# A recommendation tower on one core: the first layer's weights loaded and split later, through the activation buffers

## The chip, the cores and the metric

The kernel runs on one core of one Trainium2 chip. The time is the device time of one execution in microseconds (us), lower is better. Six things work side by side and meet through semaphores: TensorE (PE, with PEld for its weight loads), VectorE (DVE), ScalarE (ACT), GpSimd (POOL), SyncE (SP) and the 16 DMA engines.

## What is computed

A recommendation model's top part for 2048 samples. For each sample 27 rows of 128 numbers are looked up in 27 tables, all 351 dot products of pairs of these rows are formed, 16 dense features are put behind them, and a tower of three layers follows. In the reference, cut to what matters:

```python
e = jnp.stack([tbl_0[ids[:, 0]], ..., tbl_26[ids[:, 26]]], axis=1)      # 2048 x 27 x 128
dots = jnp.einsum('bnd,bmd->bnm', e, e)                                 # pairs below the diagonal
h = jnp.concatenate([z, dense_ctx], axis=1)                             # 2048 x 367
h = jnp.maximum(h @ W_top1 + b_top1, 0.0)                               # 367 x 512
h = jnp.maximum(h @ W_top2 + b_top2, 0.0)                               # 512 x 256
y = h @ W_top3                                                          # 256 x 1
```

## The kernel before

**Chunks and half-steps.** The samples are taken in 8 chunks of 256. A chunk goes through two half-steps in which PE does a written order of events: gathers, lookup units and grams; from chunk 2 on the three layers of an earlier chunk lie in between. `half_order` (L123) makes this order by giving each event a place between 0 and 1 and sorting. PE, ACT and DVE all walk the same list, each doing its share of an event, so an event's place in the list is its place in the queue of each engine.

**Two ways to look up.** 17 of the 27 tables are read by POOL: one indirect DMA for each table and half chunk (L445), 272 in all, in 5 groups of 4, 4, 3, 3 and 3 tables for each half chunk. PE transposes the rows of a group (L475), ACT copies them from PSUM into `emb` (L598), and only the transpose frees the group's buffer: the gathers of group n+5 wait for the transposes of group n. Counted from 0, groups 0 to 4 belong to the first half of chunk 0 and groups 5 to 9 to its second half, so the first 34 gathers have free buffers or early ones, and the 35th (the first of group 10) waits for the transposes of group 5.

The other 10 tables have 1000 rows and stay in SBUF. A lookup in them is a matrix product with one-hot columns. A unit is two one-hot tiles made by DVE (L735) and four matmuls (L490); a table takes 4 units, a chunk 40. The one-hot ring has 4 buffers, so DVE can be at most 4 units ahead of PE (`unit_free`, L731).

**Exactness by splitting.** Tables and w1 are held as a rounded part and a rest: ACT writes the rounded copy (`table_hi`, L690; `w1_hi`, L699) and DVE the difference (`table_lo`, L742; `w1_lo`, L780). The chunk's z is split the same way (L612, L749).

**The start.** SP loads the ten tables (512 KB each, two DMAs) into a ring of 4 stages that lies in `emb[1]`, which is idle then (L282); table k may be loaded when table k-4 is split (L379). w1 (367 x 512 floats, 0.75 MB, six DMAs, L371) is loaded into `emb[1]` behind the stages, after tables 0 and 1 and ahead of table 2. ACT rounds tables 0 and 1, then all of w1, and then table k+2 at the end of table k's units (L694 to L708). DVE does table 0 with its 4 units, table 1 with its 4 units, then the rests of w1, then tables 2 to 9 with theirs (L775 to L785). PE's list of this stretch, `first_order` (L118), has the five gathers of the first half chunk at 0.05 to 0.75, the first of them between units 4 and 5. The stretch ends with half-step (0, 1): 24 units of chunk 1, five gathers and 8 grams of chunk 0. SP's queue behind the tables is: five loads of ids for chunk 1, then w2, w3, b1, b2, then the ids of chunk 2 and the stores of grams (L384 to L398).

**The tail.** After the last gather PE does the last transposes and grams, the dot products go out to DRAM and come back as z, and the last chunk's layers run.

Of the kernel before, what the change touches and what calls it, by code (L numbers as in the profile page):

```python
# [83 lines left out]
SPLIT_FROM, SPLIT_TO = 0.25, 0.60  # L84
LAYERS = ("layer1", "layer2", "layer3")
# [37 lines left out]
def half_order(c, h):  # L123

    if h == 1:
        return merged(spread([("unit", c + 1, u) for u in range(EARLY_UNITS)]), spread(gathers_of(c, 1), offset=0.6),
                      spread(grams_of(c, 0), GRAMS_FROM, GRAMS_TO[h]))
# [18 lines left out]
def dlrm_tower(nc, dense_t, ids, lookup_ids, tables, w1, b1, w2, b2, w3, y_out):  # L146
# [6 lines left out]
    with ExitStack() as ctx:  # L153
# [27 lines left out]
        z = sbuf("z", [P, K_TILES, CHUNK])  # L181
# [5 lines left out]
        STAGE_COLS = STAGES * PART_ROWS * DIM  # L187
        w1_flat = emb[1][:, :, :, :].rearrange("p t f s -> p (t f s)")[:, STAGE_COLS:STAGE_COLS + K_TILES * HIDDEN1]
        w1_sb = w1_flat.rearrange("p (k o) -> p k o", k=K_TILES)
# [5 lines left out]
        h1_rest = sbuf("h1_rest", [P, o1_tiles - K_TILES, CHUNK])  # L195
        h2_first = sbuf("h2_first", [P, CHUNK])
# [6 lines left out]
        usual = tower(z[:, :, :], h1_rest[:, :, :], h2_first[:, :])  # L203
# [9 lines left out]
        w1_in = semaphore("w1_in")  # L213
# [21 lines left out]
        z_cleared = semaphore("z_cleared")  # L235
# [27 lines left out]
        W1_LOADS = 2 * 16 * K_TILES  # L263
# [45 lines left out]
        def _(sp):  # L309
# [16 lines left out]

            def prefetch_ids(c, part):

                sp.wait_ge(unit_ready, (c - 1) * N_UNITS + (part + 1) * UNITS_PER_PART)
                settle(sp)  # L330
                load_ids(c, part)
# [36 lines left out]
            k0 = 0  # L368
            for k in range(K_TILES):
                for part in (slice(0, W1_EVEN), slice(W1_EVEN, K_ROWS[k])):  # L370
                    sp.dma_start(w1_sb[part, k, :], w1[k0 + part.start:k0 + part.stop, :]).then_inc(w1_in, 16)  # L371
                k0 += K_ROWS[k]
# [4 lines left out]
            for k in range(STAGES, N_LOOKUP):  # L377
# [4 lines left out]
                if k - 1 < ID_PARTS:  # L382
                    load_ids(0, k - 1)
            for part in range(ID_PARTS):  # L384
                prefetch_ids(1, part)
            sp.dma_start(w2_sb[:, :, :], w2.rearrange("(k p) o -> p k o", p=P)).then_inc(weights_in, 16)
# [3 lines left out]

            sp.wait_ge(z_cleared, 1)
# [17 lines left out]
            next_chunk(0, 0)  # L409
            with sp.Fori(0, N_CHUNKS // 2 - 1) as i:  # L410
                step(i * 2 + 1, 1)
                step(i * 2 + 2, 0)
# [48 lines left out]
        def _(pe):  # L461
# [116 lines left out]
            pe.wait_ge(w1_split, 1)  # L578
# [267 lines left out]
```

## Time and profile before

| | |
|---|---|
| median of 3 runs | 400.97 us (400.48 to 401.25) |
| the profiled execution | 400.47 us, of which the span of the trace is 398.6 us |
| busy: PE / DVE / ACT / POOL | 366.4 / 256.8 / 147.4 / 271.7 us |
| chain that ended last | PE 58%, POOL 13%, DMA 11%, issue 10% of the span |
| DMA | 45.29 MB, mean 114 GB/s |

The profiled execution is 0.5 us below the median of the runs. The span's first 50 us are the loading of the ten tables; from there to 360 us PE is busy nearly without a break, and the last 39 us are the tail. POOL's busy time counts 0.95 us or more for the issue of each gather and leaves out a gap of 0.30 us behind it.

### The profile page before, as it was taken

To read this page: it belongs to the slowest core of one execution; us is meant where nothing else is said; L and a number is where in the kernel's file an instruction comes from. 1 tells how busy PE (TensorE), PEld (TensorE's weight loads), DVE (VectorE), ACT (ScalarE), POOL (GpSimd) and SP (SyncE) were. 2 spreads that over 40 slices of the span, in tenths; PEclk is the share of its full clock that TensorE was granted. 3 is DMA by queue.
4 is the path that set the end of the run, shared out by engine and by line. 5 is a ranking of instruction groups with operands and counts; after the bars stand their busy time and mean duration, and the time that the engine had idled before them with its cause. 6 is when DMAs were issued, how large, how long until landed. Compare 5 with 4: busy or idle time off the path is not lost.

```text
span 398.6 us, 9199 instructions
## 1 busy us (share of the span) xinstructions
PE 366.4 (92%) x3024; PEld 349.0 (88%) x3024; DVE 256.8 (64%) x751; ACT 147.4 (37%) x318; POOL 271.7 (68%) x279
## 2 busy tenths in 40 slices
PE   0786899999989999999999999999999999997587
PEld 0665799999989999989998999989998999986555
DVE  3988988798862786558862887368754887233010
ACT  2443233433333334433334334333433334334123
POOL 5777757777777777777777777777777777770000
PEclk9898799999999999999999999999999999999989
DMA  7999541853455317532465318532554327433300
GB/s 179 248 239 229 155 116 49 190 116 104 128 120 117 91 49 170 112 105 69 119 130 116 89 49 191 105 100 53 148 114 101 89 76 171 89 92 51 50 26 0
DMA packets 69933, 45.29 MB, mean 114 GB/s; under 512 B 54855, under 2 KB 58311, under 8 KB 69912
## 3 DMA queue, kind: packets, MB, share of 16 engines
q1 hardware_dynamic: 59577, 26.86, 29.6%
q0 software_dynamic: 8704, 17.84, 18.2%
q10 hardware_dynamic: 1630, 0.31, 0.5%
q8 instruction: 12, 0.20, 0.2%
q14 instruction: 10, 0.07, 0.1%
HBM read 39.02 MB, written 5.98 MB: 113 GB/s over the span
## 4 chain that ended last, share of the span: by engine, by line
PE 58%; POOL 13%; DMA 11%; issue 10%; DVE 3%; SPq 2%; ACT 1%; ACTq 1%; POOLq 0%
PE lookup_ps L490 24%; PE gram_ps L507 16%; POOL rows L445 13%; DMA emb<-tbl 7%; PE layer_ps L536 6%; PE layer_ps L524 5%; PE gather_ps L475 5%; DMA rows<-tbl,index 3%; PE layer_ps L544 2%; DVE one_hot L735 1%; DVE table_lo L742 1%; DMA gram_dram<-gram 1%; SPq L325 1%; SPq L371 1%; ACT table_hi L690 1%
## 5 line engine op out<-in xcount | busy, mean ns | idle before, releaser
L445 POOL DMA_INDIRECT rows<-tbl,index x272 | 271.0, 996 | 87.4 <-issue 79.9
L735 DVE TENSOR_SCALAR one_hot<-ids_all,row_number 125x256 fp32r<-125x256 int32 x648 | 202.9, 372 | 80.6 <-PE lookup_ps L490 79.2
L490 PE MATMUL lookup_ps<-one_hot,table_hi 125*128 125x256 f32 x640 | 180.1, 312 | 14.9 <-DVE one_hot L735 14.9
L490 PE MATMUL lookup_ps<-one_hot,table_lo 125*128 125x256 f32 x640 | 163.2, 285 | 0.0
L490 PEld LDWEIGHTS lookup_ps<-one_hot,table_hi 125*128 125x128 f32 x640 | 124.3, 194 | 20.7 <-issue 16.5
L490 PEld LDWEIGHTS lookup_ps<-one_hot,table_lo 125*128 125x128 f32 x640 | 124.4, 194 | 0.2
L507 PE MATMUL gram_ps<-emb 128*108 128x108 f32 x1024 | 117.0, 258 | 1.4 <-issue 0.8
L507 PEld LDWEIGHTS gram_ps<-emb 128*108 128x108 f32 x1024 | 109.1, 174 | 2.3 <-issue 1.0
L598 ACT ACTIVATE emb<-gather_ps 128x384 f32<-128x384 f32 (+1 forms) x80 | 42.8, 534 | 41.3 <-PE gather_ps L475 35.5
L604 ACT ACTIVATE emb<-lookup_ps 128x256 f32<-128x256 f32 x80 | 30.7, 384 | 63.4 <-PE lookup_ps L490 63.4
L280 ACT COPY gram<-gram_ps 108x432 f32<-108x432 f32 x64 | 33.3, 520 | 53.8 <-PE gram_ps L507 50.4
L475 PE MATMUL gather_ps<-identity,rows 128*128 128x128 f32 x272 | 43.7, 276 | 7.3 <-DMA rows<-tbl,index 6.8
L280 DVE COPY gram<-gram_ps 108x432 f32<-108x432 f32 x64 | 38.5, 602 | 17.2 <-PE gram_ps L507 14.2
L475 PEld LDWEIGHTS gather_ps<-identity,rows 128*128 128x128 f32 x272 | 31.8, 142 | 8.8 <-DMA rows<-tbl,index 8.1
L524 PE MATMUL layer_ps<-z_hi,w_hi 128*128 128x256 f32 (+2 forms) x96 | 27.4, 285 | 1.9 <-DVE z_lo L749 1.9
L524 PE MATMUL layer_ps<-z_lo,w_hi 128*128 128x256 f32 (+2 forms) x96 | 27.1, 283 | 0.0
L524 PE MATMUL layer_ps<-z_hi,w_lo 128*128 128x256 f32 (+2 forms) x96 | 27.1, 282 | 0.0
L536 PE MATMUL layer_ps<-z,w_sb 128*128 128x256 f32 x84 | 21.9, 399 | 4.4 <-ACT z L636 4.4
L536 PEld LDWEIGHTS layer_ps<-z,w_sb 128*128 128x128 f32 x84 | 16.3, 200 | 6.8 <-ACT z L636 4.6
L636 ACT ACTIVATE z<-layer_ps,b_sb 128x256 f32<-128x256 f32 x21 | 9.1, 473 | 34.6 <-PE layer_ps L524 26.3
L524 PEld LDWEIGHTS layer_ps<-z_hi,w_hi 128*128 128x128 f32 (+2 forms) x96 | 18.3, 191 | 2.4 <-issue 2.4
L524 PEld LDWEIGHTS layer_ps<-z_lo,w_hi 128*128 128x128 f32 (+2 forms) x96 | 18.4, 192 | 0.0
(36 smaller groups left out, 115.8 us busy)
## 6 DMA issues: line engine op xcount, KB each, us to landing
ids_all<-lookup_ids SPq DMA_DIRECT2D x44, 256.0 KB, 4.3
gram_dram<-gram SPq DMA_DIRECT2D x62, 91.1 KB
emb<-tbl SPq DMA_DIRECT2D x10, 448.0 KB
rows<-tbl,index POOLq DMA_INDIRECT x272
z<-gram_dram SPq DMA_DIRECT2D x14, 117.0 KB
z<-gram_dram SPq DMA_DIRECT2D x7, 104.0 KB
emb<-w SPq DMA_DIRECT2D x3, 192.0 KB
emb<-tbl SPq DMA_DIRECT2D x10, 52.0 KB
```

Source lines behind the costliest of these rows:

```text
L280: copy(gram[h][:, :, :, t:t + T_PER_BANK], src).then_inc(done, 1)
L445: pool.indirect_dma_start(rows[g][:, j * DIM:(j + 1) * DIM], None, tables[f], bass.IndirectOffsetOnAxis(index[p][:, h, f:f + 1], 0)).then_ ...
L475: last = nc.tensor.transpose(gather_ps[k % GATHER_BANKS][:, j * P:(j + 1) * P], rows[g][:, j * DIM:(j + 1) * DIM], identity[:, :])
L490: last = nc.tensor.matmul(lookup_ps[k % LOOKUP_BANKS], table[:, k, row, :], one_hot[u % UNIT_RING][:, r, :], start=(row == 0 and table is ...
L507: last = nc.tensor.matmul(gram_ps[b % 2][0:COLS, t * COLS:(t + 1) * COLS], group, group, start=True, stop=True)
L524: last = nc.tensor.matmul(layer_ps[bank][:, j * CHUNK:(j + 1) * CHUNK], w_half[0:K_ROWS[k], k, o * P:(o + 1) * P], z_half[0:K_ROWS[k], k, ...
L536: last = nc.tensor.matmul(layer_ps[o][:, 0:CHUNK], w2_sb[:, k, o * P:(o + 1) * P], to.h1[k], start=(k == 0), stop=(k == o1_tiles - 1))
L544: last = nc.tensor.matmul(layer_ps[0][0:1, 0:CHUNK], w3_sb[:, k:k + 1], to.h2[k], start=(k == 0), stop=(k == o2_tiles - 1))
L598: nc.scalar.activation(dst, src, ACT.Copy).then_inc(gather_out, 1)
L604: nc.scalar.activation(emb[p][:, :, len(GATHER) + k, :], src, ACT.Copy).then_inc(lookup_out, 1)
L636: last = nc.scalar.activation(to.h1[o], layer_ps[bank][:, j * CHUNK:(j + 1) * CHUNK], ACT.Relu, bias=b1_sb[:, o:o + 1])
L735: last = nc.vector.tensor_scalar(one_hot[u % UNIT_RING][:, r, :], table_ids, row_number[0:LOOKUP_PARTS, row:row + 1], None, ALU.is_equal)
```

## The change

w1 has no place in `emb[1]` any more. `z`, `h1_rest` and `h2_first` become views of one buffer `shared` of six tiles of 256 columns, and its first two pairs of tiles (512 columns each) are two raw buffers for w1. SP loads w1's first two tiles behind table 9 and the third when tile 0 is split. ACT and DVE split w1 tile by tile at three places of half-step (0, 1). z is no longer cleared at the start; the splits of z touch only the rows that are in use.

```diff
+W1_FROM = 0.3
 def half_order(c, h):
     if h == 1:
-        return merged(spread([("unit", c + 1, u) for u in range(EARLY_UNITS)]), spread(gathers_of(c, 1), offset=0.6),
-                      spread(grams_of(c, 0), GRAMS_FROM, GRAMS_TO[h]))
+        events = [spread([("unit", c + 1, u) for u in range(EARLY_UNITS)]), spread(gathers_of(c, 1), offset=0.6),
+                  spread(grams_of(c, 0), GRAMS_FROM, GRAMS_TO[h])]
+        if c == 0:
+            events.append(spread([("w1", 0, k) for k in range(K_TILES)], W1_FROM, 1.0))
+        return merged(*events)
...
-        z = sbuf("z", [P, K_TILES, CHUNK])
+        shared = sbuf("shared", [P, K_TILES + 2, CHUNK])
...
-        w1_flat = emb[1][:, :, :, :].rearrange("p t f s -> p (t f s)")[:, STAGE_COLS:STAGE_COLS + K_TILES * HIDDEN1]
-        w1_sb = w1_flat.rearrange("p (k o) -> p k o", k=K_TILES)
+        RAW_TILES = 2
+        w1_raw = [shared[:, :, :].rearrange("p k b -> p (k b)")[:, i * HIDDEN1:(i + 1) * HIDDEN1] for i in range(RAW_TILES)]
...
+            def load_w1(k):
+                for part in (slice(0, W1_EVEN), slice(W1_EVEN, K_ROWS[k])):
+                    rows_of_part = slice(sum(K_ROWS[:k]) + part.start, sum(K_ROWS[:k]) + part.stop)
+                    sp.dma_start(w1_raw[k % RAW_TILES][part, :], w1[rows_of_part, :]).then_inc(w1_in[k], 16)
...
             load_table(1)
-            k0 = 0
-            for k in range(K_TILES):
-                for part in (slice(0, W1_EVEN), slice(W1_EVEN, K_ROWS[k])):
-                    sp.dma_start(w1_sb[part, k, :], w1[k0 + part.start:k0 + part.stop, :]).then_inc(w1_in, 16)
-                k0 += K_ROWS[k]
             for k in range(2, STAGES):
...
+            for k in range(RAW_TILES):
+                load_w1(k)
             for part in range(ID_PARTS):
                 prefetch_ids(1, part)
+            for k in range(RAW_TILES, K_TILES):
+
+                sp.wait_ge(w1_split, k - RAW_TILES + 1)
+                load_w1(k)
             sp.dma_start(w2_sb[:, :, :], w2.rearrange("(k p) o -> p k o", p=P)).then_inc(weights_in, 16)
...
             next_chunk(0, 0)
+
+            sp.wait_ge(w1_split, K_TILES)
...
             pe.wait_ge(weights_in, WEIGHT_LOADS)
-            pe.wait_ge(w1_split, 1)
+            pe.wait_ge(w1_split, K_TILES)
...
-                nc.scalar.activation(z_hi[:, k, :], to.z[:, k, :], ACT.Copy).then_inc(z_hi_ready, 1)
+                nc.scalar.activation(z_hi[0:K_ROWS[k], k, :], to.z[0:K_ROWS[k], k, :], ACT.Copy).then_inc(z_hi_ready, 1)
...
+            def w1_high(k):
+
+                act.wait_ge(w1_in[k], W1_LOADS)
+                nc.scalar.activation(w1_hi[0:K_ROWS[k], k, :], w1_raw[k % RAW_TILES][0:K_ROWS[k], :], ACT.Copy
+                                     ).then_inc(w1_hi_ready, 1)
...
-            act.wait_ge(w1_in, W1_LOADS)
-            for k in range(K_TILES):
-                last = nc.scalar.activation(w1_hi[0:K_ROWS[k], k, :], w1_sb[0:K_ROWS[k], k, :], ACT.Copy)
-            last.then_inc(w1_hi_ready, 1)
...
-            act.wait_ge(w1_split, 1)
             run(0, 0, first_steps)
...
+            def w1_low(k):
+
+                dve.wait_ge(w1_hi_ready, k + 1)
+                nc.vector.tensor_tensor(w1_lo[0:K_ROWS[k], k, :], w1_raw[k % RAW_TILES][0:K_ROWS[k], :],
+                                        w1_hi[0:K_ROWS[k], k, :].bitcast(fp32), ALU.subtract).then_inc(w1_split, 1)
...
-            nc.vector.memset(z[:, :, :], 0.0).then_inc(z_cleared, 1)
...
-                if k == TABLES_AHEAD:
-
-                    dve.wait_ge(w1_hi_ready, 1)
-                    for n in range(K_TILES):
-                        last = nc.vector.tensor_tensor(w1_lo[0:K_ROWS[n], n, :], w1_sb[0:K_ROWS[n], n, :],
-                                                       w1_hi[0:K_ROWS[n], n, :].bitcast(fp32), ALU.subtract)
-                    last.then_inc(w1_split, 1)
                 table_low(k)
```

On DVE, at the start of the program, this stood between the units of table 1 and table 2:

```order
L742 TENSOR_TENSOR table_lo<-emb,table_hi 125x1024
L735 TENSOR_SCALAR one_hot<-ids_all,row_number 125x256 x8
L780 TENSOR_TENSOR w_lo<-emb,w_hi 128x512
L780 TENSOR_TENSOR w_lo<-emb,w_hi 122x512
L780 TENSOR_TENSOR w_lo<-emb,w_hi 117x512
L742 TENSOR_TENSOR table_lo<-emb,table_hi 125x1024
L735 TENSOR_SCALAR one_hot<-ids_all,row_number 125x256 x8
```

The three w_lo rows have left this place; tables now follow each other. On DVE in half-step (0, 1), from table 9's `table_lo` to the fourth gram copy, there stands now (of the 28 one-hots 8 are table 9's and 20 are chunk 1's):

```order
L750 TENSOR_TENSOR table_lo<-emb,table_hi 125x1024
L743 TENSOR_SCALAR one_hot<-ids_all,row_number 125x256 x28
L281 COPY gram<-gram_ps 108x108x4
L743 TENSOR_SCALAR one_hot<-ids_all,row_number 125x256 x8
L757 TENSOR_TENSOR w_lo<-shared,w_hi 128x512
L743 TENSOR_SCALAR one_hot<-ids_all,row_number 125x256 x2
L281 COPY gram<-gram_ps 108x108x4
L743 TENSOR_SCALAR one_hot<-ids_all,row_number 125x256 x10
L757 TENSOR_TENSOR w_lo<-shared,w_hi 122x512
L281 COPY gram<-gram_ps 108x108x4
L743 TENSOR_SCALAR one_hot<-ids_all,row_number 125x256 x10
L757 TENSOR_TENSOR w_lo<-shared,w_hi 117x512
```

The three rows have come in here, one at a time, each among one-hot tiles. On ACT the same stretch reads now, each w_hi behind the copy of a gram or of a lookup:

```order
L281 COPY gram<-gram_ps 108x108x4
L637 ACTIVATE w_hi<-shared 128x512
L611 ACTIVATE emb<-lookup_ps 128x64x4
L605 ACTIVATE emb<-gather_ps 128x3x32x4
L281 COPY gram<-gram_ps 108x108x4
L611 ACTIVATE emb<-lookup_ps 128x64x4
L637 ACTIVATE w_hi<-shared 122x512
L605 ACTIVATE emb<-gather_ps 128x3x32x4
L281 COPY gram<-gram_ps 108x108x4
L611 ACTIVATE emb<-lookup_ps 128x64x4
L637 ACTIVATE w_hi<-shared 117x512
```

Each w_hi is one tile of 512 columns and stands ahead of the w_lo of the same tile on DVE.

## Rows read from the trace of the kernel before

**Rows 1.** Chain of waits, first 80 us: start us, duration us, what
```profile
23.23 13.85 DMA emb<-tbl
37.10 1.07 ACT table_hi L690
...
47.52 4.40 PE lookup_ps L490 x28
...
68.89 1.89 PE lookup_ps L490 x16
```
**Rows 2.** Windows: from:to, length, busy us of each engine, PE clock, DMA share, GB/s
```profile
30.00:40.00 10.00, 6.42 (x41) 5.58 (x39) 8.67 (x22) 3.98 (x8) 7.87 (x8) 0.86 1.04 230
42.00:44.00 2.00, 2.00 (x10) 1.81 (x10) 2.00 (x4) 1.16 (x2) 1.69 (x2) 0.50 0.76 195
```
**Rows 3.** Timeline of ACT: start us, us, what, idle before and its releaser
```profile
13.69 1.67 ACT L699 ACTIVATE w_hi<-emb 128x512 fp32r<-128x512 f32 x3 [2.90 <-DMA emb<-w]
16.37 1.06 ACT L690 ACTIVATE table_hi<-emb 125x1024 fp32r<-125x1024 f32 x1 [1.02 <-DMA emb<-tbl]
```
**Rows 4.** Timeline of DVE, first 50 us
```profile
12.27 2.63 DVE L735 TENSOR_SCALAR one_hot<-ids_all,row_number 125x256 fp32r<-125x256 int32 x8
15.39 1.89 DVE L780 TENSOR_TENSOR w_lo<-emb,w_hi 128x512 fp32r<-128x512 f32 x3 [0.49 <-ACT w_hi L699]
17.46 1.23 DVE L742 TENSOR_TENSOR table_lo<-emb,table_hi 125x1024 fp32r<-125x1024 f32 x1 [0.18 <-ACT table_hi L690]
18.61 2.52 DVE L735 TENSOR_SCALAR one_hot<-ids_all,row_number 125x256 fp32r<-125x256 int32 x8
...
38.20 1.23 DVE L742 TENSOR_TENSOR table_lo<-emb,table_hi 125x1024 fp32r<-125x1024 f32 x1 [0.69 <-ACT table_hi L690]
...
45.53 1.26 DVE L742 TENSOR_TENSOR table_lo<-emb,table_hi 125x1024 fp32r<-125x1024 f32 x1
```
**Rows 5.** Timeline of PE: the first transposes, then two lookup matmuls
```profile
16.48 0.95 PE L475 MATMUL gather_ps<-identity,rows 128*128 128x128 f32 x4 [2.60 <-DMA rows<-tbl,index]
...
42.80 0.41 PE L490 MATMUL lookup_ps<-one_hot,table_hi 125*128 125x256 f32 x1
43.01 0.41 PE L490 MATMUL lookup_ps<-one_hot,table_lo 125*128 125x256 f32 x1
```
**Rows 6.** Timeline of POOL
```profile
7.63 1.89 POOL L445 DMA_INDIRECT rows<-tbl,index  x1 [0.30 <-issue]
...
16.08 1.42 POOL L445 DMA_INDIRECT rows<-tbl,index  x1 [0.30 <-issue]
17.80 1.70 POOL L445 DMA_INDIRECT rows<-tbl,index  x1 [0.30 <-PE gather_ps L475]
...
49.29 0.95 POOL L445 DMA_INDIRECT rows<-tbl,index  x1 [0.30 <-issue]
53.17 0.95 POOL L445 DMA_INDIRECT rows<-tbl,index  x1 [2.93 <-PE gather_ps L475]
```
**Rows 7.** Waits of POOL in all; groups by line, 0 to 50 us (busy us, mean ns)
```profile
POOL rows L445 <- PE gather_ps L475: 7.5, 16, 2.9
...
L445 POOL DMA_INDIRECT rows<-tbl,index x34 | 36.4, 1072 | 12.2 <-issue 11.0 <-PE gather_ps L475 1.2
```
**Rows 8.** Timeline of DVE in half-step (0, 1)
```profile
57.95 2.09 DVE L735 TENSOR_SCALAR one_hot<-ids_all,row_number 125x256 fp32r<-125x256 int32 x6 [0.65 <-PE lookup_ps L490]
...
62.66 1.41 DVE L735 TENSOR_SCALAR one_hot<-ids_all,row_number 125x256 fp32r<-125x256 int32 x4 [0.50 <-PE lookup_ps L490]
...
66.88 1.35 DVE L735 TENSOR_SCALAR one_hot<-ids_all,row_number 125x256 fp32r<-125x256 int32 x4 [0.57 <-PE lookup_ps L490]
```
**Rows 9.** Timeline of PE and chain of waits: where PE waits for rows, and the end
```profile
111.25 0.66 PE L475 MATMUL gather_ps<-identity,rows 128*128 128x128 f32 x4 [1.36 <-DMA rows<-tbl,index]
...
359.00 2.74 DMA rows<-tbl,index
361.78 0.56 PE gather_ps L475 x3
```

More of the change, by code:

```diff
@@ L185, in dlrm_tower @@
         w1_lo = sbuf("w1_lo", [P, K_TILES, HIDDEN1], fp32r)
-        STAGE_COLS = STAGES * PART_ROWS * DIM
-        w1_flat = emb[1][:, :, :, :].rearrange("p t f s -> p (t f s)")[:, STAGE_COLS:STAGE_COLS + K_TILES * HIDDEN1]
-        w1_sb = w1_flat.rearrange("p (k o) -> p k o", k=K_TILES)
+        RAW_TILES = 2
+        w1_raw = [shared[:, :, :].rearrange("p k b -> p (k b)")[:, i * HIDDEN1:(i + 1) * HIDDEN1] for i in range(RAW_TILES)]
         w2_sb = sbuf("w2_sb", [P, o1_tiles, HIDDEN2])
@@ L193, in dlrm_tower @@
         b2_sb = sbuf("b2_sb", [P, o2_tiles])
-        h1_rest = sbuf("h1_rest", [P, o1_tiles - K_TILES, CHUNK])
-        h2_first = sbuf("h2_first", [P, CHUNK])
+        z, h1_rest, h2_first = shared[:, 0:K_TILES, :], shared[:, K_TILES:o1_tiles, :], shared[:, o1_tiles, :]
         spare = emb[0][:, :, :, :].rearrange("p t f s -> p (t f s)").rearrange("p (k b) -> p k b", b=CHUNK)
@@ L201, in tower @@
             return Tower(z_sb, h1_sb, [h2_one, h1_sb[0]], h1_more[0:1, 0, :])
-        usual = tower(z[:, :, :], h1_rest[:, :, :], h2_first[:, :])
+        usual = tower(z, h1_rest, h2_first)
         final = tower(spare[:, 0:K_TILES, :], spare[:, K_TILES:o1_tiles, :], spare[:, o1_tiles, :])
@@ L211, in dlrm_tower @@
         layer_ps = [psum(f"layer_ps{i}") for i in range(LAYER_BANKS)]
-        w1_in = semaphore("w1_in")
+        w1_in = [semaphore(f"w1_in{k}") for k in range(K_TILES)]
         weights_in = semaphore("weights_in")
@@ L234, in dlrm_tower @@
         final_z_ready = semaphore("final_z_ready")
-        z_cleared = semaphore("z_cleared")
         z_hi_ready = semaphore("z_hi_ready")
@@ L262, in dlrm_tower @@
         W1_EVEN = PAIR_ROWS // 16 * 16 - 16
-        W1_LOADS = 2 * 16 * K_TILES
+        W1_LOADS = 2 * 16
         WEIGHT_LOADS = 16 * 4
@@ L389, in _ @@
             sp.dma_start(b2_sb[:, :], b2).then_inc(weights_in, 16)
-            sp.wait_ge(z_cleared, 1)
             def next_chunk(c, p):
@@ L670, in run @@
                             copy_lookup(c0 + c, (p0 + c) % 2, k // UNITS_PER_TABLE)
+                    elif what == "w1":
+                        w1_high(k)
                     elif what == "split":
@@ L744, in table_low @@
                                         ALU.subtract).then_inc(table_lo_ready, 1)
+            def w1_low(k):
+                dve.wait_ge(w1_hi_ready, k + 1)
+                nc.vector.tensor_tensor(w1_lo[0:K_ROWS[k], k, :], w1_raw[k % RAW_TILES][0:K_ROWS[k], :],
+                                        w1_hi[0:K_ROWS[k], k, :].bitcast(fp32), ALU.subtract).then_inc(w1_split, 1)
             def split_low(c, k, to):
                 dve.wait_ge(z_hi_ready, c * K_TILES + k + 1)
-                nc.vector.tensor_tensor(z_lo[:, k, :], to.z[:, k, :], z_hi[:, k, :].bitcast(fp32), ALU.subtract
-                                        ).then_inc(z_split, 1)
+                nc.vector.tensor_tensor(z_lo[0:K_ROWS[k], k, :], to.z[0:K_ROWS[k], k, :],
+                                        z_hi[0:K_ROWS[k], k, :].bitcast(fp32), ALU.subtract).then_inc(z_split, 1)
             def run(c0, order, end=None):
@@ L765, in run @@
                             make_unit(c0 + c + ahead, u)
+                    elif what == "w1":
+                        w1_low(k)
                     elif what == "split":
                         split_low(c0 + c, k, final if c == N_CHUNKS - 1 else usual)
-            nc.vector.memset(z[:, :, :], 0.0).then_inc(z_cleared, 1)
             dve.wait_ge(consts_ready, 1)
```

## The prediction

> **What bounds the kernel now.** I began with the chain of waits, because it says which stage has which limit. Its start [rows 1] is DMA, ACT and DVE: tables arrive, are rounded, are split. From 47.52 us on it is PE. The windows [rows 2] say the same from the side of resources: in 30 to 40 us the DMA engines are full (share 1.04, 230 GB/s) and DVE is busy 8.67 of 10 us, while PE has 6.42. So the first 49 us are a stage of its own. In it a table is loaded, rounded and split, and its units are made, and PE follows. After it PE is busy without a break.
>
> The second thing to read is POOL. Its busy share (68%) looks harmless, but its waits for PE come to 7.5 us in 16 cases [rows 7], and one of these is 2.93 us, at 53.17 us [rows 6]. The other 15 share 4.6 us, 0.30 each, which is the gap behind every gather. So between its first gather and its last one at 359.00 [rows 9] POOL stands truly still only once, for 2.93 - 0.30 = 2.63 us, where the 35th gather waits for the transposes of group 5. Everything after it is a row of gathers each 1.25 us behind the one before (0.95 and the gap), and PE waits for it at 111.25 (1.36 us) and at the end [rows 9]. POOL is the line that sets the end, and any gain at the start reaches the end only if the 35th gather starts earlier.
>
> **The sum, part by part**
>
> *Taken from DVE at the start.* Table 1's one-hots end at 12.27 + 2.63 = 14.90, table 2's `table_lo` starts at 17.46 [rows 4]. Between them lie 0.49 us of waiting, 1.89 us of w_lo and 0.18. ACT likewise loses 1.67 us of w_hi and its wait of 2.90 for w1's arrival [rows 3]. All of these 2.56 us lie on the stage's chain.
>
> *Taken from the DMA queue.* w1 is 367 x 512 x 4 bytes = 0.75 MB ahead of table 2. At the stage's 230 GB/s [rows 2] that is 3.3 us; against the rate that POOL's gathers leave (65.5 KB each 1.25 us, 52 GB/s), 4.2 us. Table 2's rounding starts at 16.37 [rows 3], so it can start at 13.1 or earlier, so that its end lies ahead of 14.90. Table 7's `table_lo` at 38.20 came right behind the rounding at 37.10 [rows 1, 4], so it can start at 34.0 to 34.9. The six issues of w1 leave SP's queue too, which had nothing late behind them but tables 2 and 3.
>
> *What is late next.* PE takes gather group 0 between units 4 and 5 and had to wait for its rows until 16.48 [rows 5]. DVE can be only 4 units ahead, so unit 9 waits for PE's unit 5. The fourth gather of the group was issued at 7.63 + 1.89 = 9.52 [rows 6] and its rows took 7 us to arrive, in a stretch in which the DMA engines were full. They stay full after the change, since tables 2 to 4 move up into w1's place, so I leave the arrival at 16.48. Then PE's transposes, and units 5 to 7, at the slow clock that PE had there, end at about 19.7 (a matmul starts 0.21 behind the one before [rows 5], so 0.86 a unit), and the last one-hots of table 2 end at 20.4, against 18.61 + 2.52 = 21.13 before. Of 2.56 us won in front, 0.7 is left at this point.
>
> *Then the idle gaps close.* Back to back a table costs DVE (45.53 - 38.20) / 2 = 3.67 us [rows 4]. From 20.4 that puts `table_lo` of table 7 at 20.4 + 4 x 3.67 = 35.1, just behind the arrival's bound, and that of table 9 at 42.4 instead of 45.53. The stage ends **3.1 us** earlier. If the rows of group 0 came early too, the arrival of table 7 would be the bound and the gain 4.2 at most. If arrivals moved by less than I think, table 2's 0.7 is the floor.
>
> *Handed to POOL.* From PE's side the 35th gather moves to 53.17 - 3.1 = 50.07. From POOL's side it could follow the 34th at 49.29 + 1.25 = 50.54 [rows 6], a gain of 2.63. But POOL's row itself gets shorter. A gather that starts inside a `table_lo` or w_lo takes until 0.8 us behind that instruction's end: 17.80 + 1.70 = 19.50 against 17.46 + 1.23 = 18.69, and likewise the one at 16.08 [rows 4, 6]. The 34 gathers of the first 50 us take 36.4 us [rows 7], 4.1 more than 34 x 0.95; 0.9 of that is the one at 7.63, before the change acts, and the six meetings behind 14.9 us are the other 3.2. With DVE back to back at 3.67 us a table and POOL at 3 x 1.25 = 3.75 the two keep step, so one meeting may be followed by none. If as many remain, the gain is 2.63; if few, PE's 3.1 holds. I take **2.9**, nearer to PE's side since three of the last five tables, where DVE ran back to back, met no gather.
>
> *Added to half-step (0, 1).* Three w_lo of 0.63 us (1.89 / 3) and three w_hi of 0.56 (1.67 / 3). Their cover is DVE's waiting for PE: 0.65, 0.50 and 0.57 us right around the three places [rows 8], and DVE's lead of 4 units, 4 x 0.47 us of PE's work (16 matmuls in 1.89 us [rows 1]). w_hi stands on ACT behind a copy that waits for PE, so DVE can lose part of its lead to it, but each time the lead is won back before the next. Without this cover the price would be 0.56 + 0.63 = 1.2 us for each tile. I put 0 for PE. For POOL a w_lo may hold up a gather that starts in it; the nearest row is 0.47 (1.42 - 0.95, the gather at 16.08), none is the other end, so 0 to 1.4 for three; a window of 0.63 us in a step of 1.25 meets a gather half the time and then with half its length, so I take **0.2**. Weighed against this is a rule that the Trainium skill gives (SBUF — State Buffer, Who interferes with whom): a DVE instruction with two SBUF inputs and a GpSimd instruction that reads SBUF shut each other out for a whole instruction, whichever is second. It speaks against the change, which puts three such instructions into a stretch where POOL has no slack; by it the price would be at most 3 x 0.63 = 1.9 us.
>
> *Costed at nothing.* The clearing of z lay in DVE's wait for table 0. The z splits on fewer rows have the same number of columns. w1's first tiles land ahead of chunk 1's ids: 0.5 MB is 2.2 us, the ids then land around 43, and DVE wants them at 46. w1's third tile waits for the first split on SP, with w2 and the biases queued behind it; these are wanted a half-step later, and the next index and ids loads only at the half-step's end.
>
> *Sum.* 3.1 on PE's side, 2.9 handed to POOL, less 0.2: 2.7 us. The profiled execution's 400.47 becomes 397.8. It stands 0.5 below the median of the runs, so for the median of 400.97 the forecast is **398.3 us**.
>
> **The rivals**
>
> 1. *Group 0's rows come earlier.* With 0.75 MB less in front they might land 1 to 3 us sooner, DVE runs back to back from 14.9 and only table 7's arrival bounds the stage: up to 4.2 us gained. For it: the queue is shorter. Against it: the queue is as full. Time 400.97 - 4.2 + 0.2 = 397.0. Chance 0.12.
> 2. *POOL keeps its meetings.* As many or one more gathers meet a `table_lo`, and w_lo adds some: 2.63 less 1.1 leaves 1.5. For it: the meetings are an accident of two clocks. Time 399.5. Chance 0.14.
> 3. *TensorE's clock.* In 42 to 44 us PE had the lower of its two levels, 1.2 GHz (granted 0.50), and a lookup matmul started 0.21 us behind the one before instead of 0.12 [rows 1, 2, 5]. There DVE was the limit and it cost nothing. If such a stretch of some 6 us fell behind the hand-over, where PE is the limit, PE would lose 3 us and with it the gain: 401.0. For it: the first transposes took 0.95 us behind a wait of 2.60 [rows 5] and 0.66 at 111.25 [rows 9], so a low stretch came at 16.5 too. Against it: both lie in the stage in which PE waits, and behind the hand-over it doesn't. Chance 0.06.
> 4. *The handshake costs more than the start gives.* DVE waits for w_hi, w_hi stands behind copies that wait for PE, and PE then waits for units. It decides if DVE's lead is under 1.2 us when it comes to a w_lo; then it is 3 x 1.2 = 3.6 us, the gather groups shift with PE, and the time is 400.97 - 2.7 + 3.6 = 401.9, slower. For it: DVE's waits for PE there are only about 0.5 us each, and its load in this half-step rises to that of PE. Against it: the lead of 4 units is 1.9 us. Chance 0.05.
> 5. *It does nothing:* POOL's row is bound by something that the trace does not show, and the 35th gather stays. 401.0. Chance 0.03.
>
> **How the numbers follow.** The main case has 0.60, and its own range is 397.7 to 399.6 (2.63 to 3.1 handed over, 0 to 1.4 for w_lo, 0.4 for the scatter of the runs). The range of 397.0 to 400.1 takes in rivals 1 and 2 and leaves out the rest, 0.14. About 0.2%, 0.8 us, is what a measurement of this kernel can tell from no change. Below 400.2 are the main case and rivals 1 and 2: 0.85 faster. Within 0.2% are rivals 3 and 5 and a little of 4: 0.10. Slower 0.05.
>
> **What would show it.** In the profile of the changed kernel table 2's `table_lo` starts near 14.9, the first transposes still near 16.5, table 9's `table_lo` near 42.4, the 35th gather near 50.3. PE is without idle time in half-step (0, 1), the three w_lo are seen at some 56, 61 and 65 us, and POOL's last gather starts near 356.3. I am wrong in the mechanism if the 35th gather moves and the last one does not, or if PE waits for one-hots behind a w_lo; wrong in size if `table_lo` of table 9 comes before 41.4 or after 43.5.

## The result, and the profile after

The changed kernel takes 403.67 us in the median of 12 runs (402.33 to 407.46), against 400.68 (399.09 to 401.81) for the kernel before on the same chip: a ratio of 1.0094, with a 95% interval of 1.0062 to 1.0126. The ratios here and below are taken over all executions in the fast state and are not quotients of the medians; of all executions reported one alone, of e1, was in a slow state. The changed kernel is slower by 0.9%, where 398.3 us and 85% for faster had been forecast. Its profiled execution took 404.52 us and has a span of 402.7, against 400.47 and 398.6 before: 4.1 us more.

The start did what it was to do, at least in front. DVE's timeline of the changed kernel (start us, duration us, what, idle before and its releaser):

```profile
15.04 1.27 DVE L750 TENSOR_TENSOR table_lo<-emb,table_hi 125x1024 fp32r<-125x1024 f32 x1
...
24.39 1.47 DVE L743 TENSOR_SCALAR one_hot<-ids_all,row_number 125x256 fp32r<-125x256 int32 x4 [2.69 <-PE lookup_ps L497]
...
44.34 1.27 DVE L750 TENSOR_TENSOR table_lo<-emb,table_hi 125x1024 fp32r<-125x1024 f32 x1
```

Table 2's `table_lo` starts at 15.04 instead of 17.46 [rows 4]: 2.4 us won. Table 9's starts at 44.34 instead of 45.53: 1.2 are left of 2.4. Between them stands an idle time of 2.69 us.

The 35th gather, which hands the gain to POOL, moves from 53.17 [rows 6] to 51.79. So 1.38 us reach POOL. Then this happens, in POOL's timeline from the 35th gather on:

```profile
51.79 0.94 POOL L452 DMA_INDIRECT rows<-tbl,index  x1 [4.00 <-PE gather_ps L482]
...
54.29 1.75 POOL L452 DMA_INDIRECT rows<-tbl,index  x1 [0.30 <-issue]
...
57.59 0.94 POOL L452 DMA_INDIRECT rows<-tbl,index  x1 [0.30 <-issue]
58.84 2.42 POOL L452 DMA_INDIRECT rows<-tbl,index  x1 [0.30 <-issue]
61.57 0.95 POOL L452 DMA_INDIRECT rows<-tbl,index  x1 [0.30 <-issue]
62.82 2.83 POOL L452 DMA_INDIRECT rows<-tbl,index  x1 [0.30 <-issue]
65.95 1.04 POOL L452 DMA_INDIRECT rows<-tbl,index  x1 [0.30 <-issue]
67.30 3.28 POOL L452 DMA_INDIRECT rows<-tbl,index  x1 [0.30 <-issue]
70.88 0.94 POOL L452 DMA_INDIRECT rows<-tbl,index  x1 [0.30 <-PE gather_ps L482]
```

Three gathers take 2.42, 2.83 and 3.28 us instead of 0.945: 1.48 + 1.89 + 2.33 = 5.7 us on a line that has no slack. (The one at 54.29 lost 0.8 in the kernel before too, where it started at 55.67.) DVE's timeline around the first and the last of them, in the same kernel:

```profile
57.85 0.68 DVE L757 TENSOR_TENSOR w_lo<-shared,w_hi 128x512 fp32r<-128x512 f32 x1
58.45 0.61 DVE L743 TENSOR_SCALAR one_hot<-ids_all,row_number 125x256 fp32r<-125x256 int32 x2
58.97 0.60 DVE L281 COPY gram<-gram_ps 108x432 f32<-108x432 f32 x1
59.49 1.65 DVE L743 TENSOR_SCALAR one_hot<-ids_all,row_number 125x256 fp32r<-125x256 int32 x6
61.34 1.29 DVE L743 TENSOR_SCALAR one_hot<-ids_all,row_number 125x256 fp32r<-125x256 int32 x4 [0.20 <-PE lookup_ps L497]
...
66.63 0.68 DVE L757 TENSOR_TENSOR w_lo<-shared,w_hi 117x512 fp32r<-117x512 f32 x1
67.24 0.60 DVE L281 COPY gram<-gram_ps 108x432 f32<-108x432 f32 x1
67.75 2.71 DVE L743 TENSOR_SCALAR one_hot<-ids_all,row_number 125x256 fp32r<-125x256 int32 x10
71.17 0.78 DVE L743 TENSOR_SCALAR one_hot<-ids_all,row_number 125x256 fp32r<-125x256 int32 x2 [0.71 <-PE lookup_ps L497]
```

The first held gather starts 0.3 us behind a w_lo, the second inside one (62.74 to 63.44), the third at its end; what all three have is a copy of a gram that starts within 0.6 us of their own start. The first and the third end at 58.84 + 2.42 = 61.26 and 67.30 + 3.28 = 70.58. DVE's unbroken runs end at 59.49 + 1.65 = 61.14 and 67.75 + 2.71 = 70.46. Both gathers end 0.12 us behind the run. Before, DVE had pauses of 0.50 to 0.65 us in this half-step [rows 8]; now a w_lo stands in them and what is left is 0.20 us or less.

What follows is arithmetic on POOL's line. The 17 gathers from the 35th to the 51st lose 6.6 us beyond 0.945 each, against 1.3 before, so the 52nd starts at 79.63 instead of 75.67: 3.96 later, which is 5.3 of loss less 1.38 of gain. From there to the end the changed kernel loses 6.5 us in its gathers and the kernel before lost 8.4, so some 1.9 come back, and the last gather is 2.1 late. That part does not repeat: in a second profile of the changed kernel (e8) this stretch loses 8.9, and the last gather is 3.5 late. PE now stands where it had been busy:

```profile
86.38 0.65 PE L482 MATMUL gather_ps<-identity,rows 128*128 128x128 f32 x4 [0.91 <-DMA rows<-tbl,index]
...
108.84 0.66 PE L482 MATMUL gather_ps<-identity,rows 128*128 128x128 f32 x4 [1.60 <-DMA rows<-tbl,index]
```

The other half of the 4.1 us lies behind the last gather. The end of the chain of waits, first of the changed kernel and then of the kernel before (start us, duration us, what):

```profile
361.11 2.75 DMA rows<-tbl,index
365.04 8.33 PE gram_ps L514 x64
...
382.12 5.94 PE layer_ps L543 x16
```

```profile
362.91 6.98 PE gram_ps L507 x64
...
378.63 5.33 PE layer_ps L536 x16
```

From the last gather to the end of the span it is 39.6 us before and 41.6 after, and these 2.0 us are in the last grams (1.35) and in the second layer (0.61). TensorE had its lower clock there in part. Windows of both kernels, the changed one first (from:to, length, busy us of PE, PEld, DVE, ACT and POOL, PE clock, DMA share, GB/s):

```profile
364.00:368.00 4.00, 3.42 (x25) 3.18 (x26) 0.87 (x2) 1.01 (x2) 0.00 (x0) 0.77 0.61 84
368.00:372.00 4.00, 4.00 (x34) 3.88 (x34) 0.92 (x2) 1.04 (x2) 0.00 (x0) 0.80 0.00 0
```

```profile
364.00:368.00 4.00, 4.00 (x40) 3.78 (x39) 1.22 (x2) 1.56 (x3) 0.00 (x0) 1.00 0.22 25
368.00:372.00 4.00, 4.00 (x37) 3.89 (x36) 1.22 (x2) 0.52 (x1) 0.00 (x0) 1.00 0.02 4
```

### The profile page after: what moved, and what is told of

The parts are those of the page before. It is cut to its first block, busy times and chain, and to the rows that moved or that the text cites. A ratio compares the mean times of both kernels' runs of the same rounds, so it can differ in the third digit from the quotient of the medians.

```text
span 402.7 us, 9198 instructions
## 1 busy us (share of the span) xinstructions
PE 367.2 (91%) x3024; PEld 349.6 (87%) x3024; DVE 255.6 (63%) x750; ACT 147.1 (37%) x318; POOL 272.7 (68%) x279
## 4 chain that ended last, share of the span: by engine, by line
PE 70%; POOL 9%; DMA 8%; issue 5%; DVE 5%; ACT 1%; ACTq 1%; POOLq 0%; SPq 0%
PE lookup_ps L497 29%; PE gram_ps L514 20%; POOL rows L452 9%; DMA rows<-tbl,index 7%; PE layer_ps L531 7%; PE layer_ps L543 6%; PE gather_ps L482 6%; DVE one_hot L743 3%; PE layer_ps L551 2%; DVE table_lo L750 1%; DMA gram_dram<-gram 1%; DMA index<-ids 0%; POOLq L157 0%; ACTq L294 0%; ACT emb L649 0%
## 5 line engine op out<-in xcount | busy, mean ns | idle before, releaser
L514 PE MATMUL gram_ps<-emb 128*108 128x108 f32 x1024 | 118.4, 261 | 1.4 <-issue 0.8
L514 PEld LDWEIGHTS gram_ps<-emb 128*108 128x108 f32 x1024 | 110.6, 177 | 2.2 <-issue 1.0
L543 PE MATMUL layer_ps<-shared,w_sb 128*128 128x256 f32 x112 | 27.6, 403 | 4.4 <-ACT shared L649 4.4
L543 PEld LDWEIGHTS layer_ps<-shared,w_sb 128*128 128x128 f32 x112 | 22.3, 204 | 7.8 <-ACT shared L649 4.6
L649 ACT ACTIVATE shared<-layer_ps,b_sb 128x256 f32<-128x256 f32 x28 | 11.6, 471 | 34.6 <-PE layer_ps L531 26.4
```

Of the source, the lines that this page charges most:

```text
L514: last = nc.tensor.matmul(gram_ps[b % 2][0:COLS, t * COLS:(t + 1) * COLS], group, group, start=True, stop=True)
L543: last = nc.tensor.matmul(layer_ps[o][:, 0:CHUNK], w2_sb[:, k, o * P:(o + 1) * P], to.h1[k], start=(k == 0), stop=(k == o1_tiles - 1))
L649: last = nc.scalar.activation(to.h1[o], layer_ps[bank][:, j * CHUNK:(j + 1) * CHUNK], ACT.Relu, bias=b1_sb[:, o:o + 1])
```

## The experiments

**Theory A**: DVE's unbroken runs hold POOL's gathers, and w_lo makes the runs unbroken. Its rivals: **B**, the time goes because PE and DVE wait for each other over w1 in half-step (0, 1), and POOL's long gathers follow from it; **C**, the start gives less than thought, since group 1's rows come late (below), which could stand beside A. The question within A was whether w_lo itself holds the gather (A1) or whatever DVE runs without a pause behind a copy (A2).

Eleven kernels ran. "Held" means here a gather well beyond 0.945 us in half-step (0, 1).

### e1: no rest of w1 in half-step (0, 1)

```diff
-  tensor_tensor(w1_lo[0:K_ROWS[k], k, :], w1_raw[...][0:K_ROWS[k], :], w1_hi[0:K_ROWS[k], k, :], subtract)
+  tensor_tensor(w1_lo[0:K_ROWS[k], k, 0:8], w1_raw[...][0:K_ROWS[k], 0:8], w1_hi[0:K_ROWS[k], k, 0:8], subtract)
+  nc.vector.memset(w1_lo[:, :, :].bitcast(fp32), 0.0)        # at DVE's start
```

> The changed kernel, but each w_lo of half-step (0, 1) covers 8 columns instead of 512 (w1's rest is left at zero, so the layer-1 product lacks it), waits and order kept. Theory A (the three full w_lo keep DVE running without a pause, and a gather that runs into them is shut out until DVE pauses: 1.48 + 1.89 + 2.33 = 5.7 us on POOL): gathers 35 to 52 lose about 1 us to DVE as in the kernel before, the last gather starts about 3.5 us earlier than in the changed kernel, near 357.6, time 399 to 400. Rival B (the late load of w1 and w2, or the waits for w_hi, delay the rows or SP): time stays at 403 to 404.

Measured: 399.06 us in the median, ratio 0.9941 (0.9905 to 0.9977). Between 57 and 70 us no gather takes over 1.27 us, and the 52nd starts at 72.76. With DVE's 2.0 us of w_lo gone and everything else of the change in place, including ACT's w_hi and the waits, 4.6 us of the 403.67 go (6 by the ratios 0.9941 and 1.0094, since the chips differ). That speaks for A; it does not part A1 from A2, nor exclude that B's DVE share mattered.

### e2: DVE pauses behind each w_lo

```diff
                                         w1_hi[0:K_ROWS[k], k, :].bitcast(fp32), ALU.subtract).then_inc(w1_split, 1)
+                dve.wait_ge(w1_split, k + 1)
```

> The changed kernel with one wait more on DVE behind each w_lo, for that w_lo's own semaphore, so that DVE pauses there before the next instruction. Theory A: a gather caught by a w_lo gets in at the pause; the losses of gathers 40, 42 and 44 fall from 5.7 us to under 2, time about 400. If the hold comes from the gram copy and the one-hots behind it and not from w_lo, the pause comes too early and little changes: 402 to 404. Rival B: 403 to 404.

Measured: 402.7 us, ratio 1.0023 (0.9987 to 1.0059). POOL's timeline:

```profile
62.55 2.59 POOL L452 DMA_INDIRECT rows<-tbl,index  x1 [0.30 <-issue]
65.44 0.94 POOL L452 DMA_INDIRECT rows<-tbl,index  x1 [0.30 <-issue]
66.69 3.56 POOL L452 DMA_INDIRECT rows<-tbl,index  x1 [0.30 <-issue]
```

DVE's timeline at the second of them:

```profile
66.20 0.61 DVE L281 COPY gram<-gram_ps 108x432 f32<-108x432 f32 x1
66.73 2.71 DVE L743 TENSOR_SCALAR one_hot<-ids_all,row_number 125x256 fp32r<-125x256 int32 x10
```

Two of the three holds are there as before, although a pause now stands directly behind each w_lo and both gathers start when the w_lo is over. So a w_lo by itself is not what holds the gather so long: A1 falls. What is left is the copy and the one-hots behind. The two also show what A2 does not explain. The second ends at 70.25, not 0.12 but 0.82 us behind the end of DVE's run (69.44), and the first at 65.14, while DVE runs on to 66.17. And the first hold of the changed kernel is missing: the gather at 57.56 took 0.94, with a copy at 57.81 and ten one-hots behind it.

### e3: the split of w1 one half-step later

```diff
     if h == 1: ...
-        if c == 0:
-            events.append(spread([("w1", 0, k) for k in range(K_TILES)], W1_FROM, 1.0))
     events = [...]                                            # h == 0
+    if c == 1:
+        events.append(spread([("w1", 0, k) for k in range(K_TILES)], 0.1, 0.8))
```

> The changed kernel with the three splits of w1 in half-step (1, 0) instead of (0, 1), where DVE pauses after nearly every unit because PE has more grams per unit (SP's wait for the last split moves in front of the loading of z). Theory A: each w_lo costs POOL at most its own length, 0 to 0.7 us; gathers 35 to 69 lose 1 to 3 us together, time 399 to 400.5. Rival B: as slow as the changed kernel or slower, since w1's third tile and w2 are loaded later still: 403 to 405.

Measured: 400.72 us, ratio 0.9987 (0.9957 to 1.0017), just above the 399 to 400.5 expected. The gathers 35 to 51 lose 1.2 us in all (6.6 in the changed kernel) and the 52nd starts at 72.21, but one gather of half-step (1, 0) is held, 2.17 us at 76.05, and the last one starts at 357.30, 1.7 earlier than in the kernel before. Moving w1 away helps the place and does not remove the cause.

### e4: the kernel before, with three such instructions and nothing else

The kernel before gets, at the same three places, a subtraction of 512 columns from SBUF into a part of `z_lo` that nobody reads then. There is no transfer, no wait for ACT and no later load in it.

```diff
+        if c == 0:
+            events.append(spread([("w1", 0, k) for k in range(K_TILES)], 0.3, 1.0))
 ...
+                    elif what == "w1":
+                        tensor_tensor(z_lo[...], w1_hi[0:K_ROWS[k], k, :], w1_hi[0:K_ROWS[k], k, :], subtract)
```

> The kernel before with three more DVE instructions in half-step (0, 1), at the places where the changed kernel has its w_lo: same form and size (w1_hi less w1_hi into the idle z_lo), no wait, no DMA moved. Theory A: gathers 35 to 52 lose several us more than before (1.2 then, 6.6 in the changed kernel), time 403 to 405. Rival B (loads and waits are the cause): 400.5 to 401.5, within noise of the kernel before.

Measured: 407.11 us in 4 runs, ratio 1.0162 (1.0098 to 1.0226). Its POOL timeline, and DVE's behind it:

```profile
60.35 2.42 POOL L448 DMA_INDIRECT rows<-tbl,index  x1 [0.30 <-issue]
...
64.32 2.61 POOL L448 DMA_INDIRECT rows<-tbl,index  x1 [0.31 <-issue]
...
68.52 3.67 POOL L448 DMA_INDIRECT rows<-tbl,index  x1 [0.30 <-issue]
```

```profile
68.25 0.67 DVE L770 TENSOR_TENSOR z_lo<-w_hi 117x512 fp32r<-117x512 f32 x1
68.84 0.59 DVE L283 COPY gram<-gram_ps 108x432 f32<-108x432 f32 x1
69.36 2.70 DVE L738 TENSOR_SCALAR one_hot<-ids_all,row_number 125x256 fp32r<-125x256 int32 x10
```

The same picture in a kernel that has none of the rest of the change: 2.42, 2.61 and 3.67, 5.9 us of loss, the last one ending at 72.19 where DVE's run ends at 72.06. This is the experiment that B does not survive: 2 us of work on DVE with no wait attached to it cost 5 us and more, and PE is busy without a break from 51.5 to 80 us here too. It cost even more than A had expected, and its last gather is 5.2 us late (364.22).

### e5: DVE pauses behind its eight copies of chunk 0

The changed kernel; DVE waits until its own copy has landed, and the one-hots behind the copy start 0.12 us later.

```diff
                             copy_grams(nc.vector.tensor_copy, k, gram_out_dve)
+                            if isinstance(c0, int) and c == 0:
+                                dve.wait_ge(gram_out_dve, k // 2 + 1 + GRAM_FREE)
```

> The changed kernel with a wait on DVE behind each of chunk 0's gram copies, for that copy's own semaphore, so that DVE pauses between the copy and the one-hots behind it. Theory A2 (a gather is held where a gram copy and the instructions behind it follow each other without a pause; w_lo does harm by using up the pauses): the holds of gathers 40, 42 and 44, together 5.7 us, are under 1 us, the 52nd gather starts at 73 to 74.5 instead of 79.63, time 399 to 400.5. If w_lo itself holds the gather, little changes: 402.5 to 404.

Measured: 397.0 us in 4 runs (396.42 to 397.42), ratio 0.9878 (0.9823 to 0.9932), 2 us faster than the 399 to 400.5 that A2 had expected; the 52nd gather starts at 72.03. POOL and DVE:

```profile
52.97 0.94 POOL L452 DMA_INDIRECT rows<-tbl,index  x1 [0.30 <-issue]
...
56.74 1.22 POOL L452 DMA_INDIRECT rows<-tbl,index  x1 [0.30 <-issue]
...
62.02 0.95 POOL L452 DMA_INDIRECT rows<-tbl,index  x1 [0.30 <-issue]
```

```profile
52.95 0.59 DVE L281 COPY gram<-gram_ps 108x432 f32<-108x432 f32 x1
...
61.40 0.69 DVE L757 TENSOR_TENSOR w_lo<-shared,w_hi 122x512 fp32r<-122x512 f32 x1
62.01 0.60 DVE L281 COPY gram<-gram_ps 108x432 f32<-108x432 f32 x1
62.64 3.19 DVE L743 TENSOR_SCALAR one_hot<-ids_all,row_number 125x256 fp32r<-125x256 int32 x10
```

w_lo, copy and ten one-hots in a row stand here as in the changed kernel, and DVE's load is the same. What the edit alters is that the one-hots start 0.63 us behind the copy's start instead of 0.51. The cleanest pair is the 37th gather: it starts 0.01 us behind a copy in both, at 54.29 in the changed kernel and at 52.97 here, with four one-hots behind the copy, and took 1.75 us there and 0.94 here. The one at 62.02 starts 0.01 us behind a copy with ten one-hots behind it and takes 0.95. Beside chunk 0's copies no gather takes over 1.22 us (the one at 56.74, which starts inside a w_lo and ends 0.82 us behind it). One wait at eight places gives 7.6 us against the changed kernel's 404.57 of the same chip (e8). The one-hots' run is longer, 3.19 us for ten, since gathers now get in between them. That is A2.

### e6, e7: the pause behind all copies, with the later split, and in the kernel before

```diff
                             copy_grams(nc.vector.tensor_copy, k, gram_out_dve)
+                            dve.wait_ge(gram_out_dve, (c0 + c) * GRAMS_EACH + k // 2 + 1 + GRAM_FREE)
```

e6 is e3 with this wait:

> The splits of w1 in half-step (1, 0) as in e3_split_10, and DVE's pause behind each gram copy of all chunks. Theory A2: also the meetings of the later chunks (10 us of POOL's time over the whole run in e3_split_10) mostly go; POOL is then no longer behind PE, and PE's own work from 50 us on sets the time: 397 to 399.5. If the pauses cost PE more than they give POOL: 400.5 to 402.

Measured: 396.24 us, ratio 0.9864 (0.9809 to 0.992); the gathers lose 2.3 us in all. It is 0.8 us below the range expected. With the pause there it does not matter where w1 is split.

e7 is the kernel before with this wait:

> The kernel before with DVE's pause behind each gram copy. Theory A2: gathers 35 to 272 lose 9 us to DVE in the kernel before, here under 5; the time falls by less, since PE is the limit from 155 to 290 us: 399 to 400.5. If holds are not made by copies: 400.5 to 402.

Measured: 399.45 us, ratio 0.9924 (0.9892 to 0.9956). Over the whole execution its gathers lose 5.2 us instead of 13.9. So the kernel before paid for the same thing too, in small amounts: behind 50 us it has as many gathers of over 1.2 us as the changed kernel, 14, but the longest is the one at 55.67, which took 1.75 us beside a copy that starts at 55.66. The last gather is 7.6 us earlier (351.36) and the time falls by 2.4 only, so PE's own work lay close behind POOL.

### e8: the changed kernel again

> The changed kernel again, for a second trace. Theory A: gathers 40, 42 and 44 (or their neighbours) are held again for 4 us or more together, the 52nd starts at 79 to 80.5. The last 40 us were 2.0 us longer than in the kernel before, with grams and layer 2 at a lower granted clock (8.33 against 6.98 us, 5.94 against 5.33): if that belongs to the change it is there again, if it is chance the tail is 39.6 to 40.2 us. Time 402.5 to 405.

Measured: 404.57 us in 10 runs, ratio 1.0045 (1.0011 to 1.0078). The three holds are back, within 0.05 us, though POOL is 1 us ahead: the gather at 57.88 takes 2.42 us, the one at 61.86 takes 2.78 and the one at 66.29 takes 3.28. So they are no accident of one execution. The 35th gather started at 50.83 here and at 51.79 in the first profile, so 1.4 to 2.3 us of the start's gain reach POOL. The tail was long again, 42.6 us.

### e9 to e11: the change, its start, and e4, each with the pause

e9 is the changed kernel with the wait behind all copies:

> The changed kernel (w1 split in half-step (0, 1)) with DVE's pause behind each gram copy of all chunks. Theory A2: as fast as e6_split_10_pause, since with the pauses the place of the w_lo no longer matters: 395.5 to 397.5, the 52nd gather at 72 to 73.5, the last gather near 350. If the place still matters: 398 or more.

Measured: 395.61 us in 6 runs (394.42 to 396.03), ratio 0.986 (0.9819 to 0.9902). The gathers lose 3.0 us in all, the 52nd starts at 71.82 and the last at 348.13. The groups by line, whole execution, of the changed kernel and of e9 (busy us, mean ns of one, idle before):

```profile
L452 POOL DMA_INDIRECT rows<-tbl,index x272 | 272.0, 1000 | 88.5 <-issue 80.6 <-PE gather_ps L482 8.0
```

```profile
L452 POOL DMA_INDIRECT rows<-tbl,index x272 | 260.0, 956 | 87.5 <-issue 80.0 <-PE gather_ps L482 7.5
```

POOL is 12.0 us shorter and its last gather 13 us earlier, and the time falls by 8: POOL is no longer the line that sets the end.

This is also where A2 can be counted. In the kernel before 77 of the gathers behind 50 us start between 0.6 us ahead of a copy's start and 0.9 us behind it, and 14 of them took over 1.2 us; of the other 161 none took over 1.13. In the changed kernel it is 14 of 74, and none of the other 164 over 1.14. In the five kernels with the pause behind every copy (e6, e7, e9 to e11) 354 gathers start so near a copy, and none took over 1.07. So a hold needs a copy and a pause prevents it, but four of five gathers beside a copy are not held without it either.

e10 is e9 with the first five gathers' places in PE's list at 0.2 to 0.95 instead of 0.05 to 0.75, for theory C:

```diff
-    return merged(spread([("unit", 0, u) for u in range(N_UNITS)]), spread(gathers_of(0, 0), 0.05, 0.75))
+    return merged(spread([("unit", 0, u) for u in range(N_UNITS)]), spread(gathers_of(0, 0), 0.2, 0.95))
```

> e9_after_pause with the five gather groups of the first half chunk later in the order of the start, at 0.2 to 0.95 instead of 0.05 to 0.75. Theory C (PE's waits for the rows of groups 0 and 1, passed on through the one-hot ring, hold DVE up by 2.6 us in tables 2 and 3): DVE runs back to back from table 1 or 2 on, table 9's table_lo starts at 40.8 to 42 instead of 42.1 to 44.3, the 35th gather at 48 to 49.5; the time falls by up to 1.5 us if POOL or PE pass it on: 394.5 to 396.5. If DMA arrivals bound the stage instead, table 9's stays at 42 or later and the time is e9's.

Measured: 395.0 us in 6 runs (394.1 to 396.45), ratio 0.9854 (0.9811 to 0.9896). Table 9's `table_lo` starts at 41.0 instead of 42.6 and the 35th gather at 48.63 instead of 50.29. C is right about the stage: 1.7 us of it hang on where PE asks for the first rows. The medians differ by 0.6 us, within the scatter. It is the fastest kernel of this study, level with e9.

e11 is e4 with the wait:

> The kernel before with the three extra DVE instructions of e4_before_plus and DVE's pause behind each gram copy. Theory A2: the 5.9 us that three gathers lost in e4_before_plus are under 1 us, time 399 to 401, within 0.8 us of e7_before_pause. If the extra instructions cost PE their 1.9 us by themselves: 401.3 or more.

Measured: 399.03 us, ratio 0.9941 (0.9913 to 0.9969), against 407.11 without the wait and 399.45 for e7. With the pause the three added instructions cost nothing that can be measured. Without it they cost 407.11 - 401.53 = 5.6 us.

## Why the prediction was wrong

**What bounds the kernel: right.** POOL's gathers were the line that set the end, and what moved the 52nd gather moved the last one, if not by as much. e1, e3 and e5 moved it one way, e4 the other. The sign that the prediction named for a wrong mechanism came true as well: the 35th gather came 1.38 us earlier and the last one 2.1 later.

**Taken from DVE at the start, and from the DMA queue: right in size.** Table 2's `table_lo` was to start near 14.9; it started at 15.04 and, in e8, 14.8.

**What is late next: failed in its reach.** The step looked at group 0's rows, which came at 16.35 as forecast, and then let DVE run back to back. In the profiled execution group 1's rows held it up next, and came later than before. In the chain of the changed kernel:

```profile
13.80 8.54 DMA rows<-tbl,index
22.39 1.11 PE gather_ps L482 x4
```

They were issued at 13.80 and took 8.54 us, with the DMA engines full (249 GB/s from 13.8 to 22.4). Before, group 1's transposes came at 21.54, behind rows of 13.59 and the same 249 GB/s, so why these took longer is open; in e8 they came at 21.60. PE stood, and DVE behind it, for the 2.69 us before 24.39. So table 9's `table_lo` came at 44.34 and not at 42.4. In e8 it came at 43.2 for other reasons: group 0's rows at 16.68, table 3's `table_lo` at 20.84 instead of 20.4, and from there 3.72 us a table instead of 3.67. The **3.1 us** of "idle gaps close" were 1.2 to 2.3. Part of this lay in the sum: its terms give 16.48 + 0.95 + 3 x 0.86 = 20.0 for the end of unit 7, where it put 19.7. e10, which lets PE ask for the first five groups later, gets the 42.4 and more (40.98).

**Handed to POOL: mis-sized.** Of 2.9 us 1.38 arrived in the profile of the changed kernel and 2.34 in e8.

**Added to half-step (0, 1): this step turned the sign.** It had 0 for PE, and the cover held: PE is busy 28.50 of 28.50 us from 51.5 to 80, and the handshake rival (4, the one that ended slower) did not occur. For POOL it had 0.2 us, between 0 and 1.4. Measured are 5.7 (5.6 in e8, 5.9 in e4). The mistake was in what could hold a gather. I priced an overlap with one instruction, w_lo, at half its length. What matters is how long DVE runs without a pause behind a copy, and w_lo did its harm by taking up the pauses of [rows 8], which the step had read only as cover for PE. By its own terms, too, the step gives 3 x 0.5 x 0.32 = 0.5 and not 0.2, but that is small beside what it left out. The gather at 16.08, from which the price came, was read rightly and gave no warning. It ended 0.82 us behind the end of the second of three w_lo in a row (16.68), as it would behind a `table_lo`. In e7 the same three stand, and the gather beside them takes 0.97 us, so a run without a copy in it does not hold:

```profile
15.86 0.97 POOL L445 DMA_INDIRECT rows<-tbl,index  x1 [0.31 <-issue]
```

```profile
15.31 1.89 DVE L781 TENSOR_TENSOR w_lo<-emb,w_hi 128x512 fp32r<-128x512 f32 x3 [0.64 <-ACT w_hi L699]
```

The row that could have warned was the gather of 1.75 us at 55.67 in the kernel before, beside a copy.

The rule of the Trainium skill that was weighed there (SBUF — State Buffer, Who interferes with whom) named the right two engines and the right direction, but it speaks of VectorE instructions with two SBUF inputs, such as w_lo. The trace agrees with it where a gather starts inside one: the one at 56.74 in e5 took 1.22 us. The long holds stand in runs with a copy out of PSUM in them, which has one input, and none in runs without. By the rule the price was 1.9 us at most; the measurement is three times that, and measurement decides. The Trainium skill (SBUF — State Buffer, A bandwidth-pool intuition that's wrong (but worth ruling out)) says of a GpSimd-issued DMA beside a VectorE `tensor_copy` that it is blocked until DVE's end and some 115 ns. The three holds of the changed kernel show 0.12 us, with "DVE's end" read as the end of an unbroken run that holds a copy; the second of e2 shows 0.82.

**Costed at nothing: right** as far as seen. Among the waits of PE, DVE and POOL in the changed kernel none is for w1's tiles or for chunk 1's ids, those of DVE for z's rounding are as before (23.9 us against 23.2), and e9 is faster with all of them in place.

**The tail: not in the sum at all.** It is 2.0 us longer in the profiled execution, with TensorE at the lower level in part (granted 0.77 and 0.80 in windows where it had 1.00 before), and 42.6 us in e8, where it was 0.63 and 0.51. e2 had 0.50 and 0.73 in the same two windows. A late last gather is not what brings it on. e4 has the latest of all (364.22), and its last grams took 6.97 us as before; e1 and e3 have theirs at 357.53 and 357.30, earlier than the kernel before, and a tail of 42.2 us each, with 0.62 and 0.58 granted in 360 to 364. What goes with it better is how long PE stood before the last group's transposes: 2.1 to 2.4 us in e1, e2, e3 and e8, and 1.0 to 1.1 in the kernel before, e4 and e5. But the changed kernel's first profile has 1.11 and the lower level too. The cause is open, and no experiment was made on it alone. Of the 4.1 us between the spans it is half; the runs' medians differ by 3.0.

**Was the idea worth anything?** Yes. With the pause in both, the change takes the ratio to the kernel before from 0.9924 (e7) to 0.986 (e9), and the medians from 399.45 to 395.61. The two were measured on different chips and their intervals overlap slightly, 0.9819 to 0.9902 and 0.9892 to 0.9956; by the ratios it is 2.6 us. A pair on one chip is e11 and e9, the kernel before and the changed one with the same load on DVE in half-step (0, 1) and the same pauses: 399.03 and 395.61 us, with intervals that do not meet (0.9913 to 0.9969 and 0.9819 to 0.9902). That the forecast 2.7 us of gain lie near this is in part luck, since POOL, on whose line they were added up, no longer sets the end there.

## What to carry to other kernels

Where GpSimd issues indirect DMAs without slack, a pause on VectorE is a resource: before filling one, look at what stands behind it, and count the work from one pause to the next, not the instruction that is added. If long gathers end 0.1 us behind the end of a run of VectorE, a wait of VectorE for its own copy may be worth far more than it costs: here one line took the changed kernel from 1.0094 (1.0045 in e8) to 0.986 of the time of the kernel before, and the kernel before from 401.83 to 399.45 us. And when a queue is made shorter in front, follow the second and the third thing that waits in it, not only the first.

## What the runs showed of the hardware

- **A hold of GpSimd needs a copy and lasts through the instructions behind it.** A gather whose issue met a copy from PSUM (0.60 us) and then one-hots without a break took up to 3.67 us and ended 0.12 us behind the last of them, in some cases 0.82 (e2, 70.25 against 69.44). One-hots that start 0.12 us later behind the copy were enough to let it in. Without a copy in the run a gather gets in among one-hots at 0.945, and the one-hot beside it is stretched from 0.34 to 0.55 us.
- **It is not fully regular.** In the kernel before the gather at 60.23 took 0.96 with a copy starting at 59.96, and the one at 90.79, the same 0.27 us behind its copy, took 1.48. Some 80% of the gathers beside a copy were not held. Which instant decides was not found.
- **A subtraction from two SBUF inputs behaves otherwise.** A gather that starts 0.14 to 1.0 us behind the start of a `table_lo` ends 0.82 us behind that instruction's end, and the one-hots behind it do not hold it further. One that starts with it loses nothing (45.54, 0.94 us, with the `table_lo` at 45.53 [rows 4]); there the `table_lo` takes 1.26 us instead of 1.23.
- **A gather's rows took 2.7 us** (the last one of the kernel before, with a DMA share of 0.27 from 359 to 362) **and 8.5 us** (at 13.80 in the changed kernel, with a share of 1.06 and 249 GB/s) from issue to arrival.
